# A two-layer kernel on eight cores: order of the work at the stage borders, a third result buffer, and weight units shared out by head

**Trace summary.** One profiled execution on the slowest core, in us unless ns is written; L12 is line 12 of the kernel. 1 busy time (PEld: TensorE's weight loads), 2 busy tenths in 40 slices (PEclk: granted clock), 3 DMA queues, 4 the chain that ended last, 5 costly groups with the idle time before them and its releaser, 6 DMA issues.

```text
span 2040.3 us, 28438 instructions; the slowest of 8 cores (2012.7 to 2040.3 us)
## 1 busy us (share of the span) xinstructions
PE 1735.2 (85%) x9782; PEld 889.6 (44%) x9920; DVE 1136.4 (56%) x1550; ACT 814.8 (40%) x1146; POOL 254.0 (12%) x400
## 2 busy tenths in 40 slices
PE   2799899998829999999997495799999898999967
PEld 1344444443304444444443142565565466554423
DVE  4457887888858888888885372011000100126878
ACT  3667777777823333333232241211121022117732
POOL 3100000000000011011003044000000000002435
PEclk9899999999959999999999698899999999999989
DMA  9656788655973344444367946859999999958976
GB/s 211 145 116 187 206 181 149 136 125 116 181 170 68 92 127 107 105 118 111 96 154 190 226 171 167 167 117 191 179 195 183 180 173 189 183 134 267 286 205 237
DMA packets 292455, 333.62 MB, mean 164 GB/s; under 512 B 213456, under 2 KB 230096, under 8 KB 284112
## 3 DMA queue, kind: packets, MB, share of 16 engines
q1 hardware_dynamic: 269728, 221.41, 42.7%
q0 software_dynamic: 22144, 110.21, 27.9%
q10 hardware_dynamic: 432, 0.07, 0.0%
HBM read 285.09 MB, written 71.30 MB: 175 GB/s over the span
## 4 chain that ended last, share of the span: by engine, by line
PE 35%; SPq 19%; DVE 17%; DMA 8%; ACT 7%; issue 6%; DVEq 4%; POOL 3%; ACTq 0%; POOLq 0%
SPq L2116 16%; PE psum L560 5%; PE psum L449 5%; PE psum L1927 4%; PE psum L534 3%; PE psum L2167 3%; PE psum L779 3%; PE psum L2194 3%; PE psum L472 2%; DMA e_gb<-os,e_ps 2%; DVE a_bm L375 2%; DVE a_hh L382 2%; DVE a_qb L394 2%; ACT a_qb L386 2%; PE psum L2216 2%
## 5 line engine op out<-in xcount | busy, mean ns | idle before, releaser
L779 PE MATMUL psum<-a_wgu,a_xqT 128*128 128x512 bf16 (+1 forms) x1508 | 310.5, 362 | 59.6 <-issue 38.5
L547 ACT ACTIVATE a_ex<-psum 128x1024 bf16<-128x1024 f32 (+1 forms) x320 | 280.5, 896 | 109.6 <-PE psum L540 56.6
L2204 DVE TENSOR_TENSOR e_ost<-psum,e_b2b 128x512 f32<-128x512 f32 x64 | 42.6, 689 | 464.4 <-PE psum L2194 388.1
L2167 PE MATMUL psum<-e_xTe,e_ring 128*128 128x288 bf16 x2048 | 254.9, 288 | 30.1 <-DMA e_xTe<-xs 30.1
L2177 ACT ACTIVATE e_hTe<-psum,e_b1s 128x576 bf16<-128x576 f32 x128 | 94.7, 740 | 416.2 <-PE psum L2167 416.1
L779 PEld LDWEIGHTS psum<-a_wgu,a_xqT 128*128 128x128 bf16 x1536 | 149.6, 98 | 218.6 <-issue 66.0
L2194 PE MATMUL psum<-e_ring,e_hTe 128*128 128x512 bf16 x1000 | 223.9, 384 | 22.3 <-DMA e_ring<-w2p 18.0
L2167 PEld LDWEIGHTS psum<-e_xTe,e_ring 128*128 128x128 bf16 x2048 | 200.8, 98 | 85.1 <-issue 33.4
L560 PE MATMUL psum<-a_ex,a_vs 128*65 128x512 bf16 (+3 forms) x640 | 176.5, 358 | 20.9 <-ACT a_sT L568 20.8
L449 PE MATMUL psum<-a_xnT,a_wqk 128*128 128x512 bf16 x470 | 138.1, 392 | 46.7 <-DMA a_xnT<-a_xnb 42.8
L2194 PEld LDWEIGHTS psum<-e_ring,e_hTe 128*128 128x128 bf16 x1024 | 100.7, 99 | 144.1 <-issue 27.7
(11 more groups left out here) (179 smaller groups left out, 2099.8 us busy)
## 6 DMA issues: line engine op xcount, KB each, us to landing
e_ring<-w1p POOLq DMA_DIRECT2D x32, 1024.0 KB, 29.8
e_ring<-w2p POOLq DMA_DIRECT2D x32, 1024.0 KB, 18.8
a_row<-wgu SPq DMA_DIRECT2D x44, 512.0 KB, 5.4
os<-e_ost SPq DMA_DIRECT2D x32, 512.0 KB, 3.2
a_row<-wd_flat SPq DMA_DIRECT2D x22, 512.0 KB, 6.1
xs<-a_zero POOLq DMA_DIRECT2D x9, 1024.0 KB, 16.8
a_xt<-x SPq DMA_DIRECT2D x16, 512.0 KB, 7.6
s<-a_so SPq DMA_DIRECT2D x32, 256.0 KB, 3.8
```

The costliest lines, as they stand in the source:

```text
L547: k_ex[n] = done_by(A.activation(pair(ex[n % 3], c, 512, 2, w), pair(pq[2 * (n % 2)], c, 512, 2, w), AF.Exp), p.sed)
L779: inst = T.matmul(pq[b + gu][:, 0:hw], xqT[t % 2][:, j * 128:(j + 1) * 128], wgu[:, o + j * hw:o + (j + 1) * hw], start=(j == 0), stop=(j ...
L2167: inst = T.matmul(pq[b + n][:, 0:HALF], wp[:, j * 512 + (hc % 4) * 128: j * 512 + (hc % 4 + 1) * 128], xTe[e % 2][:, j * CAP + n * HALF: j ...
```

**Old kernel.**

| what | value |
|---|---|
| time, median of 3 | 2044.89 us (2039.22 to 2170.67) |
| profiled execution | 2042.11 us; span of the slowest core 2040.3 us (cores 2012.7 to 2040.3) |
| TensorE busy | 1735.2 us, 85% of the span |
| VectorE / ScalarE / GpSimd busy | 56% / 40% / 12% |
| attention's last product / VectorE's last work for attention | ends at 566.4 us / 584.6 us |
| first FFN product | starts at 604.9 us |
| FFN tiles | about 606 to 1070 us |
| first four slices | about 1070 to 1255 us |
| experts | 1285 to 1833 us |
| last four slices, then output product | 1833 to 1978 us, then to 2040 us |
| chain that ended last | TensorE 35%, SyncE's queue 19% (16% in the issue of the experts' transposing loads), VectorE 17%, DMA 8% |

**Computes.**

```python
# layer 0
xn = layernorm(x)
s = causal_attention(xn)                       # 16 heads of 64
g = silu(fp4_ffn(xn, w_gate, w_up, w_down))    # blocks of 16, E2M1 grid, hidden 2816
x = x + s * g
# layer 1
xn = layernorm(x)
z = xn * (norm_w / sqrt(mean(xn * xn) + eps))
a, c, d = sigmoid(z @ A.T + A_b), sigmoid(z @ C.T), sigmoid(z @ D_.T)
h = c * scan(a, d * (z @ B.T))                 # h[l] = a[l]*h[l-1] + (d*b)[l]
s = h @ out_w.T + out_b + xn
g = silu(xn + moe(rmsnorm(xn)))                # 8 experts, top 2, hidden 2048, exact gelu
x = x + s * g
```

**Change tried.**

- Attention: each step's share of the weight units is multiplied by a factor of its head pair, 1.25 for the first down to 0.5 for the last, with the total kept. The first FFN tile's x row is loaded, normed, quantized and transposed as a 67th unit.
- FFN: in each tile the first gate and up products come ahead of the last quantization of the tile before, and the first silu and gating follow at once. Some layer-1 weights of the first slice are scaled earlier.
- First slices: the second slice's chunk 0 runs ahead of the first slice's chunk 3; the scan's carry is kept per slice. Token rows start at chunk step 4, not 1. Of the first eight expert pieces, four were issued ahead of the chunks, two behind the scatters and two behind the last chunk; now one follows chunk 3, one chunk 4, two stand among the scatters, and four wait for the first expert's `xTe`.
- Experts: three buffers for a result block in place of two.
- End: the output product waits for the `hT` chunk that it reads, not for the last ones; one gate step moves from before it to within it.

```diff
+
+        def load_xr(t):
+            if t >= NT or t in k_xr:
+                return
+            r_ = row[(NU + t) % 3]
+            after(Y, k_rfree.get(NU + t - 3))
+            k_xr[t] = done_by(Y.dma_start(out=r_[:], in_=x_h.ap()[t * 128:(t + 1) * 128, :]),
+                              p.rowl[(NU + t) % 3], 16)
+
+        def norm_x(t):
+            if t >= NT:
+                return
+            r_ = row[(NU + t) % 3]
+            after(A, k_xr[t])
+            k_xin[t] = done_by(A.activation(r_[:], r_[:], AF.Identity,
+                                            bias=c0[:, t:t + 1], scale=rstd[:, t:t + 1]),
+                               p.sed)
+
         k_rl, k_rfree, k_qout = {}, {}, {}
 
         def load_row(u):
...
                 return
             kind, s, gu, r = UNITS[u]
             if kind == "d":
...
                     k_ws[s].append(k_qfree[n])
+            norm_x(0)
+            n = nq[0]
+            nq[0] += 1
+            k_rfree[NU], k = yield from quant(row[NU % 3][:], qb[n % 3][:], 64, k_xin[0],
+                                              k_qfree.get(n - 3))
+            load_xr(3)
+            after(Y, k)
+            k_xq[0] = k_qfree[n] = done_by(Y.dma_start_transpose(
+                out=xqT[0][:].rearrange("p (j c) -> p j c", j=ND), in_=qb[n % 3][:]),
+                p.qbo[n % 3], 16)
 
...
 
         wt = [0.35 + shape(n)[1] / 512 for n in range(NS)]
-        wsum = sum(wt)
+        PACE = (1.25, 1.1, 1.08, 1.08, 1.08, 1.08, 0.85, 0.5)
+        psum_ = sum(wt[n] * PACE[STEPS[n][0]] for n in range(4, NS))
...
                     pass
                 tail(pend.pop(0)[0])
             if n >= 4:
-                work(NU * 6.1 * wt[n] / (wsum - WHEAD))
+                work(NU * 6.1 * wt[n] * PACE[hp] / psum_)
             if last and qt == 3:
                 filler(1e9)
...
                               p.x1o[t % 2], 16)
             l1.row_stats(t, g_, k_mx[t])
 
-        for t in range(3):
-            load_xr(t)
-        norm_x(0)
-        x_first(0)
         norm_x(1)
-        x_second(0)
         for t in range(NT):
             prev = t >= 1
             end = t == NT - 1
+            gate_up(t, 0)
+            silu(t, 0)
             if prev:
                 h_first(t - 1, 2)
-            gate_up(t, 0)
             if t >= 2:
                 gate_half(t - 2, 1)
             if end:
                 l1.first_weights(*(k_rfree[NU + t - i] for i in range(3)))
+            gated(t, 0)
             x_first(t + 1)
             if prev:
                 h_second(t - 1, 2)
             gate_up(t, 1)
-            silu(t, 0)
-            gated(t, 0)
             norm_x(t + 2)
             if t >= 3:
                 l1.z_row(t - 3, gg[(t - 3) % 2][:])
...
             gated(t, 3)
+            if end:
+                l1.scale_first(2, k_gu[t, 3])
             gate_up(t, 4)
             h_first(t, 1)
             if t >= 2:
                 mix_mult(t - 2)
             h_second(t, 1)
             if end:
+                l1.scale_first(3, None)
                 l1.z_transpose(2)
-                l1.scale_first(2, k_gu[t, 3])
             if prev:
                 gate_half(t - 1, 0)
             if t >= 2:
...
         l1.z_row(l - 2, gg[(l - 2) % 2][:])
+        l1.scale_first(4, None)
         h_second(l, 2)
-        l1.scale_first(4, None)
         l1.z_transpose(3)
         l1.coefficients(0, l - 1)
         l1.first_chunk({0: k_h[l, 3], 1: k_h[l, 3], 2: k_h[l, 4], 3: k_h[l, 4],
...
         load_sx(l)
+        l1.scale_first(7, None)
         down(l, 0)
...
     b2b = [place(f"b2b{i}", [128, D], F32, qa + (20 + 4 * i) * KB) for i in range(2)]
-    ost = [place(f"ost{i}", [128, D], F32, qa + (28 + 4 * i) * KB) for i in range(2)]
+    ost = [place(f"ost{i}", [128, D], F32, wa + (156, 160, 57)[i] * KB) for i in range(3)]
...
                 if n == "a":
                     after(V, k_g["a"][r])
-                    init = zcol[:] if ch == 0 else carry[0]
+                    init = zcol[:] if ch == 0 else carry[nk]
                     V.tensor_tensor_scan(gs["b"][r][:], gs["a"][r][:], gs["b"][r][:],
                                          init, ALU.mult, ALU.add)
-                    carry[0] = gs["b"][r][:, 511:512]
+                    carry[nk] = gs["b"][r][:, 511:512]
                     V.drain()
+                    if nk == 0 and ch == 2:
+                        carry[nk] = cry[:, 0:1]
+                        V.tensor_copy(cry[:, 0:1], gs["b"][r][:, 511:512])
+                    if nk == 1 and ch == 0:
+                        carry[nk] = cry[:, 1:2]
+                        V.tensor_copy(cry[:, 1:2], gs["b"][r][:, 511:512])
                 else:
                     if n == "c":
                         after(V, k_g["c"][r])
...
             after(G, l1.k_gateup, l1.k_down)
-            for i in range(4):
-                load_piece()
+            order = [(0, 0), (0, 1), (0, 2), (1, 0), (0, 3)]
+            order += [(nk, ch) for nk in range(1, K0) for ch in range(nk == 1, 4)]
+            k_ch = {}
             for n in range(1, 4 * K0):
-                chunk(n // 4, n % 4, g1st)
-                next_weights()
+                chunk(*order[n], g1st)
+                k_ch[n] = k_hT[n % 2]
                 if n == 4:
                     logits()
                 if n == 6:
                     ranks()
-                token_row(2 * n - 2)
-                token_row(2 * n - 1)
+                if n == 1 or n >= 4:
+                    next_weights()
+                if n >= 4:
+                    token_row(2 * n - 8)
+                    token_row(2 * n - 7)
             last_slot = G.to_reg(SLOTS - 1)
+            after(G, k_ch[3])
+            load_piece()
+            after(G, k_ch[4])
+            load_piece()
             after(G, r_.k_pos, l1.k_fill)
             for tc in range(NT):
                 after(G, k_t[tc])
+                if tc in (6, 11):
+                    load_piece()
                 for ps in (ps1, ps2):
                     k_sc = done_by(G.indirect_dma_start(
                         out=xs_h.ap(), out_offset=bass.IndirectOffsetOnAxis(ps[:, tc:tc + 1], 0),
                         in_=tall[:, tc * D:(tc + 1) * D], in_offset=None,
                         bounds_check=last_slot, oob_is_err=False), p.scs, 16)
-            for i in range(2):
-                load_piece()
             k_first = k_hT[(n_ch[0] - 1) % 2]
 
 
...
             load_b2c(0)
-            after(G, k_first)
-            for i in range(2):
+            after(G, k_first, k_xT[0])
+            for i in range(4):
                 load_piece()
             k_h = {}
             k_o = {}
...
                 for blk in range(NFULL):
-                    o_ = ost[ost_n[0] % 2]
-                    k_o_free = k_o.get(ost_n[0] - 2)
+                    o_ = ost[ost_n[0] % 3]
+                    k_o_free = k_o.get(ost_n[0] - 3)
                     for half in range(2):
                         b = 4 + (blk % 2) * 2 + half
                         after(T, k_mm2.get(b), k_bank.get(b))
...
                     k_o[ost_n[0]] = done_by(Y.dma_start(
-                        out=os_h.ap()[s0:s0 + 128, :], in_=o_[:]), p.oss[ost_n[0] % 2], 16)
+                        out=os_h.ap()[s0:s0 + 128, :], in_=o_[:]), p.oss[ost_n[0] % 3], 16)
                     ost_n[0] += 1
                 b = 4 + (NFULL % 2) * 2
                 after(T, k_mm2.get(b))
...
+            k_oall = [*(k_o[ost_n[0] - i] for i in range(1, 4)), *k_r[NE - 1]]
 
...
+            k_last = {}
...
-                    gate_step()
+                    k_last[ch] = k_hT[(n_ch[0] - 1) % 2]
+                    if (nk, ch) != (ND - 1, 3):
+                        gate_step()
             k_ab = ab_free[ND - 1]
 
 
...
-            after(T, k_ow, k_hT[0], k_hT[1], l1.k_cast)
+            after(T, k_ow, l1.k_cast)
             def load_x(tc):
...
                 load_x(tc + 3)
-                if tc < 3:
+                if 1 <= tc <= 4:
...
                     b = 4 + (tc % 2) * 2 + half
-                    after(T, k_ps.get(b), k_mm2.get(b), k_bank.get(b))
+                    after(T, k_ps.get(b), k_mm2.get(b), k_bank.get(b), k_last[tc // 4])
                     T.matmul(pq[b][:], ones[:], obr[:, half * 512:(half + 1) * 512],
```

More of the change, by code:

```diff
@@ L94 @@
              "stx0", "stx1", "pod", "scs", "zfs"]
-SEM_GROUPS = {"rings": 8, "osr": 2, "b2l": 1, "wfs": 3, "xts": 8, "xrs": 3, "b2s": 2, "oss": 2, "gas": 4,
+SEM_GROUPS = {"rings": 8, "osr": 2, "b2l": 1, "wfs": 3, "xts": 8, "xrs": 3, "b2s": 2, "oss": 3, "gas": 4,
               "fin": 4, "zbo": 2, "ztr": 4, "zrf": 1, "x2l": 4, "xld": 8, "xtr": 4, "rowl": 3, "qbo": 3, "wqk": 2,
@@ L326, in stats @@
                 load_x(i + NX)
+        k_xr, k_xq, k_xin = {}, {}, {}
+        def load_xr(t):
[13 more added lines that the diff above has]
+                               p.sed)
         k_rl, k_rfree, k_qout = {}, {}, {}
@@ L331, in load_row @@
             if u >= NU:
```

(5 more changed lines are left out.)

**Outcome.** New time over old: 0.967, so faster.

The changed kernel takes 1982.8 us (median of 4 runs, 1965.94 to 2002.56) against 2042.06 us for the kernel before in the same comparison: ratio 0.967, 95% interval 0.9598 to 0.9741. The profiled execution took 1972.63 us, with 69.2 us less span than before (2040.3 to 1971.1). The time lies in the forecast range, 7 us above its middle; how the sum is made up is another matter. Some executions of these kernels run slower, with a lower granted clock on some cores; the ratios leave them out (2002.56 us is one), and the profile of the first experiment is of such an execution, so that only its stage lengths are used.

A forecast was written before the change was run, and what follows sets the result against it. TensorE was taken to bound most of the kernel, leaving holes at stage borders to win back. The terms 26 + 26 + 5 + 8 + 4 = 69 us gave 1976 us, 8 in 10 between 1950 and 2006.

The forecast's parts named there:

- First slices, gain 26 us: First four slices: later token rows and pieces end ScalarE's 19.6 us wait, the other slice's chunk covers most of 7.8 us.
- Attention's end, gain 26 us: Attention to FFN: late weight units and x tile 0's work move into attention, cutting TensorE's 38.5 us hole by 26 us.
- The part kept: Hole before the FFN: the x unit's own quantization and transpose and the last units' lag stay, about 12 us.
- FFN, nothing in the sum: FFN tiles: TensorE nearly full, so the sum held no term for the stretch; a loss appeared only as a risk.
- way to the other side: FFN gating overfills VectorE, up to 40 us; w2 waits and 20 us delay; near 2055 us; slower by over 2%: 0.02.
- First expert, net 5 us: First expert: the 30.1 us wait for its rows shrinks, but four pieces come late for w2; net gain 5 us.
- Third result buffer: Experts: removes 15.4 us of waits for VectorE, but DMA engines are 0.99 busy, so half is taken, 8 us.
- End, 4 us: Kernel's end: the changes there were to give 4 us.

The follow-up runs named there:

- the first experiment: The changed kernel with token rows from chunk step 1 and the four first expert pieces ahead of the chunks put back; ratio 0.9931 to the kernel before.

**Why the time came out as forecast, and where the steps did not.**

**The main cause** of the 3.3% is when the first loads for the experts start. The kernel before starts four 128x4096 pieces of the first expert's w1 at the beginning of the first four slices, and makes the token rows from the first chunk on; the changed one starts both later. With both put back the kernel takes 0.993 of the time of the kernel before, where the change has 0.967: by the ratios some 53 of the 67 us are theirs, of which up to 9 us in the later experts may be spread between comparisons. In the slices themselves that is 34 us: 143.3 us on the median core after the change, 177.2 us before it, and 177.2 us with both put back. With the pieces alone put back the slices take 167.9 us, with the rows alone 152.0 us, so 24.6 us of the 33.9 are the pieces' and 8.7 the rows'. The pieces make every load beside them late: the last transposed chunk of z lands 25 to 37 us after its issue with early pieces and 3.0 to 3.5 us after it without, and the first token rows land after 28 us or more with them and 5 to 10 us without. The rest of the 53 us lies behind the slices, for the most part in the first expert's wait for its w2 pieces. The reordered chunks do not help while both are early: that run kept them. Whether late loads would gain as much with the old order of the chunks was not run.

- *First slices, gain 26 us by removing ScalarE's wait and hiding that for the last transposes:* the place was right, the size was 34 us. The mechanism was half right. The forecast took the early token row as what must move, held by pieces. With the rows alone early TensorE waits for ScalarE only 0.7 to 4.1 us; with the pieces alone early it waits 15 to 27 us for the transposes of z, which the reordered chunk did not hide. Two smaller changes were not in the sum: the wait for the scaled weights fell from 9.9 to 3.0 us on the median core, and one of 8.3 us for the last FFN tile's transposed rows is new. Of the 34 us, 27 are less idle time and 6 less busy time of TensorE, whose granted clock over the slices rose from 0.87 to 0.94; what the clock alone gave is not separated.
- *Attention's end, gain 26 us:* 19 us on the median core (36.3 to 17.2). The part kept was sized at 12 us and is 17: on the slowest core the x unit starts only when its row is normed, for which VectorE stands 3.7 us, and the transpose of x waits its turn on SyncE's queue behind a 5.1 us issue for the down weights and lands at 581.1 us. With every head pair's factor at 1 the hole is 28.3 us, so 11 us are the factors' and, by difference, 8 the x tile's place.
- *FFN, nothing in the sum:* this step failed. The stretch from the first FFN product to the first slice product grew from 470.8 to 480.3 us. The forecast had the mechanism as its way to the other side only, at up to 40 us. The earlier gating stands in VectorE's queue ahead of the last quantization of the tile before, whose transposed rows then come 1 to 3 us late for the down product. With the old order back the stretch is 468.3 us, so the new order costs 12 us. (The time of that way, near 2055 us, is also more than its own terms give: 1976 + 40 + 8 + 20 is 2044 us.)
- *First expert, net 5 us:* the wait for its rows fell from 29.4 to 10.4 us, and the w2 pieces, held back for that, came late by 0 to 22 us depending on the core. On the median core the net is 19 us; on the slowest, which makes the time, it is a loss of about 3 us (18.5 gained, 21.8 lost). Issuing the pieces at once makes the wait for the rows 30 to 37 us on six of the cores and the time about 15 us longer. The forecast's 5 us lie between these two and match neither: it did not see that the cores would part. What goes with the difference is which of two loads is issued first once the first expert's rows are there: its four w2 pieces on GpSimd's queue or the second expert's transposing load on SyncE's. Over the changed kernel and the five of the experiments that hold the pieces back (48 cores), the pieces went first on 18, and TensorE waited 1.4 to 4.0 us there; on 27 of the 30 where the transposing load went first it waited 6.5 to 55.7 us, though the lead was mostly 0.2 to 0.6 us, and on the other three 1.4 to 1.6 us. Holding that load until the pieces are issued is the next thing to try; no run has set that order alone.
- *Third result buffer, 8 of 15 us because the DMA engines are full:* the reason fits and the size was about so. The waits for result blocks fell from 17.6 us to nothing on the median core, and the w2 waits rose from 11.0 to 16.3 us. With two buffers put back the experts take 6 to 7 us more. But the stretch as a whole lost 18 us, and the other 11 were not in the sum. What they are is open.
- *End, 4 us:* 1 us on the median core (204.1 to 203.2), 5.6 us between the slowest ones.

So between the slowest cores 69.2 us were measured for 69 forecast, and that close a match is luck. Against their terms the slices came out 11 us better, the experts 11 us and the end and attention itself 3 us; the FFN came out 12 us worse, the first expert 8 us and the hole at attention's end 5 us. By the ratio the gain is 67 us, with an interval from 53 to 82 us. The long w2 wait sets the slowest core in the profiled execution: the two cores with the longest ones, 23.7 and 14.8 us, end last, at 1971.1 and 1969.8 us. It may also make most of the spread of the runs, which one profile does not show.

**What to carry to other kernels.**

A prefetch that its user does not need yet delays every small load that the present stage waits for. Start it behind the last small load, piece by piece, and look for the delay under whatever name the list of waits gives it. When a wait has two causes in sequence, taking one away shows the other, so put each back alone before crediting either, and read both the stage and the whole time: here the pieces cost more in their stage and the rows more in the whole. Where two large loads on different queues become free at the same moment, set their order by a wait, or it will differ from core to core, as it did here. An order that lets an engine start sooner on the new tile can hold the old tile's last product: in a stage whose VectorE is 84% busy, as the FFN here, what counts is which result the fullest engine waits for next.

**What the runs showed of the hardware.**

A transposing load slows far more beside plain loads than its size suggests, and which of the two is late goes with the order of issue. The first expert's rows, 576 x 1024 bf16 or 1.18 MB, held SyncE's queue for 4.8 us and landed 6.9 us after the issue with few other loads in flight, and held it for 30.3 us beside four w2 pieces. The Trainium skill, "DMA: Bandwidth & Descriptors", section "Latency and other measured facts", has 261 GB/s for a transposing DMA in one kernel; an estimate from that page is 4.5 us for 1.18 MB. The load with few others in flight stays below that figure (1.18 MB in 6.9 us from issue to landing is 171 GB/s), and the one beside the pieces, which landed after 32.3 us, reaches 37 GB/s.

The pieces suffer as well. In the trace's list of DMA issues from 1150 to 1300 us, core 1, the median time to landing is, with the pieces issued 0.7 us ahead of the first expert's transposing load, and then, in the changed kernel, 0.2 us behind the second expert's:

```profile
e_ring<-w2p POOLq DMA_DIRECT2D x4, 1024.0 KB, 18.9
e_xTe<-xs SPq DMA_TRANSPOSE x2, 22.7
```

```profile
e_ring<-w2p POOLq DMA_DIRECT2D x4, 1024.0 KB, 48.5
e_xTe<-xs SPq DMA_TRANSPOSE x2, 43.6
```

In the 48 cores counted above, the first piece landed 10.9 to 14.7 us after its issue where the pieces went first, and 24.5 to 74.5 us after it on the 27 cores with a long wait, where the transposing load did.
